# A Mamba-style scan layer and a routed expert layer in one kernel: slot table laid out by place, first batch's softplus on ScalarE and VectorE

## The edit

Seven things are changed.

- The slot table is laid out as (place, expert) and not as (expert, place): the address of an entry is place*32 + expert. The two transfers between it and `slots` (the fill at the start, the load after routing) then have 32 entries of a partition side by side.
- `WARM` is 1 and not 6.
- In batch 0, `onep` = 1 + e is made by ScalarE for all four quarters (before: two by GpSimd, two by VectorE), and `delta - onep` by VectorE (before: GpSimd). The `corr` and `Ln` steps stand earlier in the programs, at n = 5.
- GpSimd's first products with B wait for all four `dxd` tiles of batch 0, and not each for its own.
- The statistics of x for batches 1, 2 and 3 are taken at n = 3 and n = 4 of the first `front` and at n = 2 of the second (before: n = 1, 2, 3 of the first); their roots on GpSimd move with them.
- For the first normalisation VectorE prepares the negated mean and variance + eps, so GpSimd does two operations and not four.
- Two of VectorE's `hidden_up` steps of batch 2's shared expert move: from (16, 0) to (15, 3) and from (17, 0) to (17, 2).

```diff
@@ -61,7 +61,7 @@
 Y_LAG = 5
 SUM_LAG = 7
 TURN = [0, 2, 1, 3]
-WARM = 6
+WARM = 1
 AHEAD = 6
 BIG = 1.0e6
 LEAD = 2
@@ -421,7 +421,7 @@
                     sp.dma_start(x2_rows[T:T + CAP, :], y[0:CAP, 1, 0, :]).then_inc(filled, 16)
                     for k in range(2):
                         sp.dma_start(ffn_rows[k][T:T + CAP, :], y[0:CAP, 1, 0, :]).then_inc(filled, 16)
-                    sp.dma_start(slot_table.rearrange("(e c) k -> c e k", c=CAP), slots[:]).then_inc(filled, 16)
+                    sp.dma_start(slot_table.rearrange("(c e) k -> c e k", c=CAP), slots[:]).then_inc(filled, 16)
                     sp.dma_start(ffn_rows[0][AT_END[0] * P:T, :].rearrange("(t p) d -> p t d", p=P),
                                  y[:, 1, 0, :].unsqueeze(1).to_broadcast([P, len(AT_END), D])).then_inc(filled, 16)
                 if n < B:
@@ -465,7 +465,7 @@
                     for k in range(2):
                         sp.wait_ge(slots_written[k], 16 * TT * K * B // 2)
-                    sp.dma_start(slots[:], slot_table.rearrange("(e c) k -> c e k", c=CAP)).then_inc(slots_loaded, 16)
+                    sp.dma_start(slots[:], slot_table.rearrange("(c e) k -> c e k", c=CAP)).then_inc(slots_loaded, 16)
                 for piece, m, c in pieces:
                     (front if piece == "front" else post)(m, c)
                 s = b * N + n
@@ -769,14 +769,14 @@
                 for i in ([j] if n == 7 else []) if b > 0 else [j - 1] if n == 4 and j >= 1 else [3] if (n, j) == (5, 0) else []:
                     act.wait_ge(abs_ready, 4 * b + i + 1)
                     nc.scalar.activation(soft[:, i], onep[:, i], ACT.Exp, scale=-1.0).then_inc(exp_ready, 1)
-                if n == 8 and b > 0:
-                    act.wait_ge(exp_ready, 4 * b + j + 1)
-                    nc.scalar.activation(onep[:, j, :], soft[:, j], ACT.Identity, bias=1.0).then_inc(onep_ready, 1)
-                if n == 9:
-                    act.wait_ge(corr_ready, 4 * b + j + 1)
-                    if j == 0 and b > 1:
+                for i in ([j] if n == 8 else []) if b > 0 else [j - 2] if n == 4 and j >= 2 else [j + 2] if n == 5 and j < 2 else []:
+                    act.wait_ge(exp_ready, 4 * b + i + 1)
+                    nc.scalar.activation(onep[:, i, :], soft[:, i], ACT.Identity, bias=1.0).then_inc(onep_ready, 1)
+                for i in ([j] if n == 9 else []) if b > 0 else {(5, 0): [0], (5, 1): [1], (5, 2): [2], (5, 3): [3]}.get((n, j), []):
+                    act.wait_ge(corr_ready, 4 * b + i + 1)
+                    if i == 0 and b > 1:
                         nc.scalar.preload_act_table_set("natural_log_exp_and_others")
-                    nc.scalar.activation(soft[:, j], soft[:, j], ACT.Ln, bias=1.0).then_inc(ln_ready, 1)
+                    nc.scalar.activation(soft[:, i], soft[:, i], ACT.Ln, bias=1.0).then_inc(ln_ready, 1)
             def post(n, j, b):
@@ -901,7 +901,7 @@
                     then(last)
                     for t in range(TT):
                         last = nc.vector.bn_aggr(mv[:, place, t, :], stat[:, place, t, :])
-                    if what != "x" and b == B - 1:
+                    if (b == 0 if what == "x" else b == B - 1):
                         then(last)
                         nc.vector.tensor_scalar(shift[:, place, :], mv[:, place, :, 0], -1.0, None, ALU.mult)
                         last = nc.vector.tensor_scalar(vpe[:, place, :], mv[:, place, :, 1], EPS, None, ALU.add)
@@ -944,25 +944,27 @@
                         nc.vector.tensor_scalar(nrm[:, i, :], xall[:, 0, i], rstd[:, 0, i:i + 1], shift[:, 0, i:i + 1], ALU.mult, ALU.add).then_inc(xn_ready, 1)
                 if b == 0 and n == 2 and j < 2:
                     nc.vector.tensor_copy(xnT[0][:, 2 * j + 1, :], wait_full(dve, "xnT", 0, 2 * j + 1)).then_inc(taken("xnT", 0, 2 * j + 1), 1)
-                if b == 0 and n < B:
-                    if n == 0:
+                rows = {(0, 0): 0, (0, 3): 1, (0, 4): 2, (1, 2): 3}.get((b, n))
+                if rows is not None:
+                    if rows == 0:
                         dve.wait_ge(tile_loaded[j], 16)
                     elif j == 0:
-                        dve.wait_ge(x_loaded[n - 1], 16)
-                    variance("x", n, j, xall[:, n, j, :])
+                        dve.wait_ge(x_loaded[rows - 1], 16)
+                    variance("x", rows, j, xall[:, rows, j, :])
                 if b == 0 and n == 4:
                     dve.wait_ge(abs_ready, j + 1)
                     nc.vector.tensor_scalar(delta[0][:, j, :], wait_full(dve, "draw", 0, j), bdt[:, j:j + 1], 0.0, ALU.add, ALU.max).then_inc(taken("draw", 0, j), 1)
-                if b == 0 and n == 8 and j >= 2:
-                    dve.wait_ge(exp_ready, j + 1)
-                    nc.vector.tensor_scalar(onep[:, j], soft[:, j], 1.0, None, ALU.add).then_inc(onep_ready, 1)
                 if (n, j) == (7, 1):
                     ps = wait_full(dve, "bc", b, 0)
                     nc.vector.tensor_copy(bct[:, b % 2].rearrange("p a e -> p (a e)"), ps[:, 0:TT * XE]).then_inc(taken("bc", b, 0), 1)
-                for i in ([j] if n == 8 else []) if b == 0 else [4 * (n - 8) + j - 1] if 1 <= 4 * (n - 8) + j <= 4 else []:
+                for i in ([j] if n == 5 else []) if b == 0 else [4 * (n - 8) + j - 1] if 1 <= 4 * (n - 8) + j <= 4 else []:
                     dve.wait_ge(onep_ready, 4 * b + i + 1)
                     nc.vector.scalar_tensor_tensor(out=onep[:, i], in0=onep[:, i], scalar=1.0, in1=soft[:, i],
                                                    op0=ALU.subtract, op1=ALU.subtract).then_inc(corr_ready, 1)
+                if n == 5 and b == 0:
+                    dve.wait_ge(corr_ready, j + 1)
+                    wait_taken(dve, "draw", 0, j)
+                    nc.vector.tensor_tensor(delta[0][:, j, :], delta[0][:, j, :], onep[:, j], ALU.subtract).then_inc(log1p_ready, 1)
                 if n == 9 and b == 0:
                     dve.wait_ge(ln_ready, j + 1)
                     add_delta(b, j)
@@ -1087,11 +1089,11 @@
                 then(nc.vector.tensor_reduce(possel[:, :, :], picked[:, :, :, :], AX_X, ALU.add))
                 then(nc.vector.tensor_scalar(over[:, :, :], possel[:, :, :], float(CAP), BIG, ALU.is_gt, ALU.mult))
                 then(nc.vector.tensor_tensor(over[:, :, :], over[:, :, :], possel[:, :, :], ALU.add))
-                then(nc.vector.scalar_tensor_tensor(out=dest[:, :, :], in0=topf[:, :, 0:K], scalar=float(CAP), in1=over[:, :, :],
+                then(nc.vector.scalar_tensor_tensor(out=dest[:, :, :], in0=over[:, :, :], scalar=float(E), in1=topf[:, :, 0:K],
                                                     op0=ALU.mult, op1=ALU.add))
                 if b >= 2:
                     dve.wait_ge(slots_written[k], 16 * TT * K * (b // 2))
-                nc.vector.tensor_scalar(desti[:, k, :], dest[:, :, :].rearrange("p a k -> p (a k)"), -1.0, None, ALU.add)
+                nc.vector.tensor_scalar(desti[:, k, :], dest[:, :, :].rearrange("p a k -> p (a k)"), -float(E), None, ALU.add)
                 nc.vector.tensor_scalar(entry[:, k, :, :, 1].bitcast(F32), wsel[:, :, :], SCALE, None, ALU.mult)
                 nc.vector.tensor_copy(entry[:, k, :, :, 0], tok[:, b * TT:(b + 1) * TT].unsqueeze(2).to_broadcast([P, TT, K])).then_inc(dest_ready, 1)
@@ -1140,7 +1142,7 @@
                     destine(b)
                 if (n, j) in ((11, 1), (13, 1), (15, 1), (16, 1) if b == B - 2 else (17, 0)):
                     hidden_gate(b, (n - 10) // 2)
-                if j == 0 and n in ((12, 14, 16, 17) if b == B - 2 else (12, 14, 16, 18)):
+                if (n, j) in ((12, 0), (14, 0), (15, 3) if b == B - 2 else (16, 0), (17, 2) if b == B - 2 else (18, 0)):
                     hidden_up(b, (n - 11) // 2)
             nc.vector.memset(carry[:, :], 0.0)
@@ -1229,7 +1231,7 @@
                 s, dt = divmod(u, 4)
                 b, n = divmod(s, N)
                 if n == 0:
-                    pool.wait_ge(dxd_ready, 4 * b + dt + 1)
+                    pool.wait_ge(dxd_ready, 4 * b + dt + 1 if b else DT)
                 if dt == 0:
                     pool.wait_ge(b_spread[s % BC_RING], 16 * (s // BC_RING + 1))
                 if s >= 2:
@@ -1237,17 +1239,11 @@
                 nc.gpsimd.tensor_tensor(dbx[:, s % 2, dt, :], dxd[b % 2][:, dt, :], bcb[:, s % BC_RING], ALU.mult).then_inc(dbx_ready, 1)
             def front(n, j, b):
-                if b == 0 and n < 3 and j == 3:
-                    root(n, NORM["x", n])
-                if b == 0 and n == 8 and j < 2:
-                    pool.wait_ge(exp_ready, j + 1)
-                    nc.gpsimd.tensor_scalar(onep[:, j, :], soft[:, j], 1.0, None, ALU.add).then_inc(onep_ready, 1)
-                if b == 0 and n == 9:
-                    pool.wait_ge(corr_ready, j + 1)
-                    wait_taken(pool, "draw", 0, j)
```

(8 more changed lines are left out.)

## The program it belongs to

```python
xn = LN(x)                                            # (4, 512, 512)
delta_raw, Bm, Cm = split(xn @ W_xproj.T, [64, 80])   # 64, 16 and 16 columns
delta = softplus(delta_raw @ W_dt.T + b_dt)           # (4, 512, 512)
dA  = exp(delta * A)          # for each n of 16
dBx = (delta * xn) * Bm[n]
h_t = dA_t * h_{t-1} + dBx_t  # along the 512 tokens
y   = sum_n C[n] * h + xn * D_param
x1  = x + LN(y)
# routed layer on x2 = LN(x1)
topk_idx, topk_w = router(x2)          # 3 of 8 groups, then 4 of 32 experts
slots[expert, place] = (token, weight) # place < 80, in token order
out = sum_slots weight * (silu(Xp @ W_gate) * (Xp @ W_up)) @ W_down
out += (silu(x2 @ shared_gate.T) * (x2 @ shared_up.T)) @ shared_down.T
result = x1 + LN(out)
```

## Where the time went without the edit

| quantity | value |
|---|---|
| time, median of 3 runs | 840.97 us (838.24 to 844.44) |
| the profiled execution's own time | 845.34 us, span 843.5 us |
| TensorE busy | 724.5 us (86% of the span) |
| VectorE busy | 563.6 us (67%) |
| GpSimd busy | 557.8 us (66%) |
| ScalarE busy | 443.1 us (53%) |
| first scan starts | 41.18 us |
| last matmul of the scan part ends | about 546 us |
| experts start, last expert's weighing | 619.2 us, 798.6 us |
| granted TensorE clock, mean | 0.952 of full |

### Its profile

How to read it: one execution, slowest core, us unless ns; L and a number is a source line. 1 busy time by engine, 2 the same in 40 slices (tenths; PEclk the granted TensorE clock), 3 DMA queues, 4 the chain that set the end, 5 groups by cost and what they waited for, 6 DMA issues and landing times.

```text
span 843.5 us, 10829 instructions
## 1 busy us (share of the span) xinstructions
PE 724.5 (86%) x3388; PEld 429.2 (51%) x3388; DVE 563.6 (67%) x908; ACT 443.1 (53%) x737; POOL 557.8 (66%) x506
## 2 busy tenths in 40 slices
PE   4179878788589999769996979989999999999983
PEld 2145444444245546335553535534477788777731
DVE  6987999999999988999997999947200000000046
ACT  3498978899446789744665835431122222222213
POOL 2796899898679799857979956541633444443335
PEclk9679999999989999979999989999999999999997
DMA  7655111112101023100101400037039999999597
GB/s 222 149 187 201 40 37 43 32 40 100 26 26 38 1 65 117 46 26 26 26 25 51 138 25 1 1 87 312 2 100 340 344 342 326 341 334 350 127 338 269
DMA packets 45484, 111.79 MB, mean 133 GB/s; under 512 B 12816, under 2 KB 12816, under 8 KB 41344
## 3 DMA queue, kind: packets, MB, share of 16 engines
q1 hardware_dynamic: 38272, 100.74, 34.9%
q0 software_dynamic: 7168, 10.53, 5.6%
HBM read 88.55 MB, written 22.73 MB: 132 GB/s over the span
## 4 chain that ended last, share of the span: by engine, by line
PE 57%; DVE 19%; POOL 9%; issue 7%; ACT 5%; DMA 2%; SPq 1%; DVEq 0%; POOLq 0%; ACTq 0%
PE ps_sum L638 14%; PE ps_misc L534 12%; PE ps_ht L509 8%; PE ps_ht L647 6%; PE ps_sum L595 6%; DVE arena L916 6%; POOL arena L1237 6%; DVE y L926 2%; PE ps_sum L534 1%; ACT ps_dA L719 1%; PE ps_misc L509 1%; DVE stat L899 1%; PE ps_dA L534 1%; PE ps_ht L534 1%; DVE onep L964 1%
## 5 line engine op out<-in xcount | busy, mean ns | idle before, releaser
L916 DVE TENSOR_TENSOR_SCAN arena<-ps_dA,arena 128x512 f32<-128x512 f32 x256 | 304.5, 1212 | 23.6 <-ACT ps_dA L719 10.1
L719 ACT ACTIVATE ps_dA<-arena,nA 128x512 f32<-128x512 f32 x256 | 177.5, 693 | 124.5 <-DVE arena L916 122.4
L509 PEld LDWEIGHTS ps_ht<-ident,arena 128*128 128x128 f32 x1024 | 124.9, 147 | 175.2 <-issue 110.2
L509 PE MATMUL ps_ht<-ident,arena 128*128 128x128 f32 x1024 | 163.4, 286 | 43.3 <-DVE y L926 32.4
L1237 POOL TENSOR_TENSOR arena<-xnT,arena 128x512 f32<-128x512 f32 x128 | 164.5, 1305 | 28.9 <-DVE arena L916 25.5
L1237 POOL TENSOR_TENSOR arena<-arena 128x512 f32<-128x512 f32 x128 | 160.6, 1275 | 33.6 <-DVE arena L916 32.9
L595 PE MATMUL ps_sum<-arena,ident 128*128 128x512 f32 x256 | 135.1, 611 | 0.0
L1172 DVE TENSOR_TENSOR arena<-arena,ps_sum 128x192 f32<-128x192 f32 x32 | 11.3, 355 | 176.3 <-ACT arena L839 176.3
L638 PE MATMUL ps_sum<-arena 128*128 128x96 f32 x1024 | 120.0, 276 | 0.4 <-issue 0.4
L638 PEld LDWEIGHTS ps_sum<-arena 128*128 128x128 f32 x1024 | 116.9, 192 | 1.1 <-issue 1.1
L1317 POOL DMA_INDIRECT ffn_rows<-arena,slots x32 | 45.5, 1423 | 97.6 <-ACT arena L846 97.3
(11 more groups left out here) (269 smaller groups left out, 843.4 us busy)
## 6 DMA issues: line engine op xcount, KB each, us to landing
arena<-in_wexp SPq DMA_DIRECT2D x32, 1536.0 KB, 8.9
arena<-b_rows SPq DMA_DIRECT2D x64, 256.0 KB, 3.3
ffn_rows<-y SPq DMA_DIRECT2D x4, 1024.0 KB, 5.8
x_rows<-nrm SPq DMA_DIRECT2D x4, 1024.0 KB, 6.0
arena<-ffn_rows SPq DMA_DIRECT2D x8, 512.0 KB, 11.0
out<-arena SPq DMA_DIRECT2D x8, 512.0 KB, 3.7
ffn_rows<-shout SPq DMA_DIRECT2D x14, 256.0 KB, 2.1
xall<-in_x SPq DMA_DIRECT2D x3, 1024.0 KB, 8.1
```

The costliest lines, as they stand in the source:

```text
L509: last = nc.tensor.transpose(dst[0:src(j).shape[1], j * width:j * width + k], src(j), ident[0:k, 0:k])
L719: nc.scalar.activation(ps_dA[u % DA_RING], delta[b % 2][:, dt, :], ACT.Exp, scale=nA[:, dt, n:n + 1]).then_inc(dA_ready, 1)
L916: nc.vector.tensor_tensor_scan(h[:, s % 2, dt], ps_dA[u % DA_RING], dbx[:, s % 2, dt, :], 0.0, ALU.mult, ALU.add).then_inc(h_ready, 1)
```

## A guess before measuring

The experts were taken as bound by TensorE, busy 168.0 of 168 us, so savings there reach the end. Terms: 2.0 + 0.6 + 3.7 - 0.3 = 6.0 us, from 840.97 to 835.0 us, range 830.5 to 840.0.

## On the chip

New time over old: 0.9929, so faster.

The changed kernel takes 834.94 us (median of 7 runs, 833.35 to 837.38) against 840.97 us for the kernel before (7 runs, 838.24 to 844.44). The ratio is 0.9929 with a 95% interval of 0.9911 to 0.9947: 4.5 to 7.5 us less, well clear of noise and under 1%.

What follows compares the result with a forecast made beforehand.

Steps and rivals of the forecast that it cites:

- The experts' start: Start of the experts: ten dummy matmul instructions go, 4.3 us; TensorE then waits under 1 us for gathers; 3.7 us saved.
- The last normalisation: Last normalisation of batch 3: a shared-expert step moved back lets one addition of x go earlier, 0.6 us saved.
- The first scan: Start of batch 0: first scan near 39.2 us instead of 41.18 us, 2.0 us saved, counted in full in the total.
- The moved statistics: Batch 3's statistics of x (four of 0.62 us) now in batch 0's scans, VectorE busy 22.4 of 30 us; counted as nothing.
- 0.3 us given back for unevenness: Batch 0's scans, with batch 3's statistics of x now in them: 0.3 us subtracted from the summed savings.
- The clock as the strongest way to the other side: Before the experts: late gathers idle TensorE 2.5 us or more, clock drops; with delayed scans it ends at 842.5 us.

## Looking back

### Why the prediction was right on the total and wrong on one part

The kernel went from 840.97 to 834.94 us, and the main cause of the gain is the start of the experts. Five dummy matmuls ahead of them were removed, and the gathered token rows landed in time, so TensorE, which is busy without a gap for 168 us from there on, started the experts 4.16 us earlier (2.15 us instead of 6.31 us from the first dummy matmul to the first weight matmul). With six dummy matmuls put back into the changed kernel the ratio to the kernel before was 0.9981 instead of 0.9929, which is 4.4 us. The kernel before with one dummy matmul and the new table layout alone took 834.97 us beside 841.85 us for the kernel before (at least 3.5 us less), and the changed kernel with the old preparation of batch 0 took 835.52 us beside 840.45 us: without the new preparation of batch 0 the gain stays.

The prediction was 835.0 us, made of 2.0 us at the first scan, 0.6 us in the last normalisation and 3.7 us at the experts, less 0.3 us.

- **The experts' start, 3.7 us.** Right in kind, and sized a little low: 4.16 us. The prediction took 4.3 us for the removed instructions and gave back 0.6 us, as TensorE might wait up to 1 us for the gathers. In one profile of the changed kernel it did not wait for them, in the other 0.34 us, which did not delay the first weight matmul. The table's load became 1.4 us shorter (3.0 to 1.6 us), where 1 us was guessed, and it is worth more than a shorter wait: with the old layout and one dummy matmul TensorE waited 1.6 us in two pieces, the experts started 1.28 us later, and in that one execution the granted clock was at 0.50 for 3.4 us, which cost another 1.6 us in the first expert. The Trainium skill's page "DMA: Bandwidth & Descriptors", section "Why small descriptors are slow (HBM only)", says that each packet carries a fixed overhead, which weighs more the smaller it is. The trace agrees: 2,560 pieces of 8 bytes took 3.0 us and 80 pieces of 256 bytes 1.6 us.
- **The last normalisation, 0.6 us.** Right on the wait. A shared-expert step stood ahead of the first addition of x on VectorE while its own input was late. Moved behind it, the stretch from the first shared-expert matmul behind the scan part to the transposes of the normalised rows went from 16.51 to 15.87 us, 0.64 us, and it was 15.87 us too in the kernel with the old preparation of batch 0. What the prediction left out is the clock behind this wait. TensorE idled 2.61 us there without the move and 1.98 us with it. Both profiles without the move show a lower clock behind the idling, but only two of the six with it; in the other four the stretch up to the dummy matmul was another 1.6 us shorter. Two profiles against six are too few to say that the move brings this.
- **The first scan, 2.0 us at the end of the kernel.** This is the step that failed: the gain arises where it was forecast, but the medians do not show it at the end. The mechanism at the start was right: GpSimd's product of SBUF tiles holds up VectorE's product of two SBUF tiles. With GpSimd let in early again the `dxd` products took 1.64 us instead of 0.69 us, and the first scan started 19.46 us behind the first softplus step instead of 18.16 us. (The 0.68 us that the prediction names as a product's price alone is an addition's in its rows; the product alone takes 0.69 us.) The Trainium skill's page "SBUF — State Buffer", section "SBUF: two separate sides", describes a port pair that the two engines lock for a whole instruction. The trace agrees: VectorE's product, begun while GpSimd's ran, ended 0.55 us behind it, as if most of its 0.69 us had still been to do. The new preparation made the first scan 2.5 us earlier (18.16 us instead of 20.66 us behind that step), more than the 2.0 us forecast. But the prediction added what it saw at 40 us to the end at 840 us as if the scans between were rigid. With the old preparation put back, the kernel took 835.52 us beside 835.13 us: 0.4 us, not 2.0 us, with an uncertainty that is an estimate of about 2.2 us from the spread of the six runs each.
- **The moved statistics, counted as nothing, and 0.3 us given back for unevenness.** The statistics were not run alone. Together with the rest of the preparation they stand in those 0.4 us.
- **The clock as the strongest way to the other side.** The prediction feared that late rows would let TensorE idle and its clock fall ahead of the experts. In the changed kernel it waited 0.34 us at most there, and the granted clock was 1.00. With the old table layout and one dummy matmul the clock did fall, in the one execution there is, so the danger was real, and with the short table load it did not come about in any of the five profiles that have it with one dummy matmul.

That the total came out within 0.1 us is luck. The part at the experts was 0.5 us low, and the first scan, forecast at 2.0 us, shows 0.4 us. The parts that hold, 4.2 us and 0.6 us, make 4.8 us, and the kernel with only those and the old preparation is 4.9 us faster than the one before by the medians (840.45 to 835.52 us), with an interval of 4.2 to 7.4 us. The whole change's 6.0 us has one of 4.5 to 7.5 us, and 0.1 us is far below either.

What stays open is where the 2.5 us go. Between the first scan and the end of the scan part, the profiled kernels with the new preparation and its common wait took 501.9 to 502.2 us, the one whose products wait each for its own tile 504.1 us, and those with the old preparation 498.9, 503.1 and 505.2 us. In the profiles the scan part even ends earlier with the new preparation and its common wait, at 539.9 to 541.9 us in four, than with the old one, at 543.5 to 546.4 us in three. But two of those three executions were slow ones of their kernels (840.30 us is the slowest of five, and 845.34 us lies above all seven timed beside it), so this does not settle it. One execution of a kind differs from another by more than the gain that is looked for, and stretches at the lower clock are part of it: from 75.0 to 78.4 us the granted clock was 1.00 in one profile of the changed kernel and 0.50 in the other. With 6 runs on each side, a loss in the scans and a mere dilution in their noise can't be told apart.

### What to carry to other kernels

A gain can be counted in full where the stages behind it have no slack and no choice: ahead of a stretch in which TensorE is busy for 168 of 168 us, 4.16 us arrived whole; ahead of 500 us of scans that four engines share, 2.5 us did not show. Ask of filler work that keeps a clock up whether the thing waited for is already there; it can go only if the wait goes with it, so shorten the load that stands ahead of the wait in the same change. And where one engine's instruction blocks another's, holding one back can be the faster order: here GpSimd's late start brought the first scan 1.3 us forward.

### What the runs showed of the hardware

TensorE's clock fell after little idling. In the kernel with the old table and one dummy matmul it fell from 2.4 to 1.2 GHz behind waits of 0.67 and 0.94 us with work between them, about 1 us after the experts had begun. Waits of 0.20 to 0.34 us at the same place, in three other profiles, were followed by a granted clock of 1.00.

The same gap can end either way. In the last normalisation TensorE idled 1.98 us in both profiles of the changed kernel, the same program. Of the sixteen transpose instructions behind the gap, the second eight took 1.69 us in the first profile and 1.04 us in the second:

```profile
557.02 1.69 PE L509 MATMUL ps_ht<-ident,nrm 128*128 128x128 f32 x8
```

```profile
558.71 1.04 PE L509 MATMUL ps_ht<-ident,nrm 128*128 128x128 f32 x8
```

From the first shared-expert matmul behind the scan part to the dummy matmul this is 67.05 us against 65.41 us, 1.6 us between two executions of one program. Over the six profiles with this gap it was 65.4 us in four and 67.1 us in two; in the two kernels where TensorE idled 2.61 us it was 67.7 us in both.

VectorE and GpSimd block each other both ways. In the kernel whose products wait each for its own tile, GpSimd's product, started 0.17 us behind an addition of two tiles on VectorE, took 1.64 us while the addition took its usual 0.68 us; in the changed kernel six such products in a row take 1.23 us each:

```profile
37.02 7.37 POOL L1239 TENSOR_TENSOR arena<-xnT,arena 128x512 f32<-128x512 f32 x6 [9.16 <-DVE xnT L972]
```

Long pieces also helped the transfer that fills the table at the start, from 9.5 to 4.5 us from issue to landing, though no engine shows a wait for it there.

The start is uneven: the changed kernel's first scan stood at 38.38 us in one profile and at 39.69 us in the other, with the same program, and the difference arose ahead of the softplus (20.22 and 21.54 us).
